# GpSimd scales two heads ahead of the norm's root work and adds the residual later in the turn

**Trace summary.** The page is one execution under the profiler, slowest core; times in us unless marked ns, Lnnn a source line. Parts: engine busy times, 40 slices in busy tenths (PEclk is TensorE's granted clock), DMA queues, the critical chain, the costliest instruction groups (busy, mean ns, idle before and its releaser), DMA issues.

```text
span 2586.9 us, 58638 instructions
## 1 busy us (share of the span) xinstructions
PE 2185.7 (84%) x18574; PEld 2101.8 (81%) x18574; DVE 1548.9 (60%) x5133; ACT 1205.5 (47%) x3994; POOL 1143.5 (44%) x2150
## 2 busy tenths in 40 slices
PE   3559888988888898888888988998888489999997
PEld 3558888888888888888888888888888478888887
DVE  3525666666566666666655666666665367666663
ACT  3324555554445545554444554554444144444443
POOL 0112344443444333444443443444433346676777
PEclk9767988898889889998888999999888689999999
DMA  9474433344343444344433344444344033333332
GB/s 197 98 202 132 112 91 93 97 102 112 91 96 98 101 110 105 94 96 100 113 91 91 100 103 113 102 97 97 98 110 112 17 64 65 68 65 63 64 66 29
DMA packets 306781, 249.27 MB, mean 96 GB/s; under 512 B 86370, under 2 KB 299457, under 8 KB 306673
## 3 DMA queue, kind: packets, MB, share of 16 engines
q1 hardware_dynamic: 249660, 217.42, 33.9%
q0 software_dynamic: 41984, 19.26, 5.7%
q10 hardware_dynamic: 15093, 12.03, 1.8%
HBM read 121.53 MB, written 108.18 MB: 89 GB/s over the span
## 4 chain that ended last, share of the span: by engine, by line
PE 65%; issue 13%; POOL 7%; DVE 6%; DMA 4%; ACT 3%; SPq 1%; POOLq 0%; DVEq 0%; ACTq 0%
PE bank L1576 60%; PE bank L1741 3%; POOL probs L791 3%; DVE zs L1498 1%; DMA bias_raw<-in_L_attn_b_qkv 1%; PE bank L1876 1%; DVE k_hl L1223 1%; POOL rs L717 1%; DVE zs L1497 1%; DMA h_res<-h_rows 1%; POOL out_rows L872 1%; DVE neg_max L1317 1%; DMA v_rows<-v_out 1%; ACT k_hl L948 1%; DMA img<-in_x 1%
## 5 line engine op out<-in xcount | busy, mean ns | idle before, releaser
L791 POOL TENSOR_TENSOR probs<-probs,row_inv 83x330 f32<-83x330 f32 x256 | 187.3, 732 | 435.4 <-DVE row_inv L1321 431.8
L1741 PE MATMUL bank<-ident,probs 83*83 83x83 f32 x1024 | 141.0, 267 | 212.7 <-POOL probs L791 200.8
L1741 PEld LDWEIGHTS bank<-ident,probs 83*83 83x83 f32 x1024 | 113.7, 173 | 238.1 <-issue 214.0
L1576 PE MATMUL bank<-pt_h,v_h 83*128 83x168 f32 (+1 forms) x1024 | 299.9, 294 | 0.5 <-issue 0.5
L1576 PE MATMUL bank<-pt_l,v_h 83*128 83x168 f32 (+1 forms) x1024 | 288.4, 283 | 0.0
L1576 PE MATMUL bank<-pt_h,v_l 83*128 83x168 f32 (+1 forms) x1024 | 288.0, 284 | 0.0
L979 ACT ACTIVATE probs<-bank,neg_max 83x165 f32<-83x165 f32 x512 | 197.9, 392 | 174.7 <-DVE neg_max L1317 173.4
L1326 DVE TENSOR_TENSOR pt_l<-bank,pt_h 83x332 fp32r<-83x332 f32 x256 | 125.5, 490 | 246.6 <-ACT pt_h L986 246.4
L986 ACT CAST pt_h<-bank 83x332 fp32r<-83x332 f32 x256 | 110.6, 432 | 339.2 <-PE bank L1741 315.4
L773 POOL DMA_INDIRECT slot_rows<-z_row,slot_i x128 | 220.4, 1722 | 40.3 <-issue 37.3
L872 POOL DMA_INDIRECT out_rows<-y_out,token_i x128 | 205.9, 1608 | 47.3 <-issue 39.2
(11 more groups left out here) (248 smaller groups left out, 8221.2 us busy)
## 6 DMA issues: line engine op xcount, KB each, us to landing
v_rows<-v_out SPq DMA_DIRECT2D x128, 288.0 KB, 2.6
v_h<-v_rows SPq DMA_DIRECT2D x128, 288.0 KB, 4.1
v_l<-v_rows SPq DMA_DIRECT2D x128, 288.0 KB, 5.4
v_rows<-v_out SPq DMA_DIRECT2D x128, 240.0 KB, 2.9
q_h<-q_h SPq DMA_DIRECT2D x32, 330.0 KB, 3.5
slot_rows<-empty_row ACTq DMA_DIRECT2D x8, 1313.0 KB
zs_in<-slot_rows SPq DMA_DIRECT2D x32, 328.2 KB
up_raw<-in_L_ffn_w SPq DMA_DIRECT2D x8, 768.0 KB, 6.1
```

The source lines that it names most:

```text
L791: nc.gpsimd.tensor_tensor(p, p, row_inv[:, g, :].unsqueeze(2).to_broadcast([T0, 2, S]), ALU.mult).then_inc(probs_ready, 1)
L1576: last = nc.tensor.matmul(dst, lhs, rhs, start=start and n == 0, stop=stop and n == len(pairs) - 1)
L1741: last = nc.tensor.transpose(probs_t_bank[0:T0, kt * SP + t * T0:kt * SP + (t + 1) * T0], probs[:, g % 3, t, kt * T0:(kt + 1) * T0], ident ...
```

**Old kernel.**

| what | before |
|---|---|
| time, median of 3 runs | 2594.05 us (2593.12 to 2598.22) |
| the profiled execution's own time | 2589.18 us |
| its span in the profile | 2586.9 us |
| TensorE busy | 2185.7 us (84%) |
| VectorE busy | 1548.9 us (60%) |
| ScalarE busy | 1205.5 us (47%) |
| GpSimd busy | 1143.5 us (44%) |
| mean granted TensorE clock | 0.89 |

**Reference program.**

```python
h = concat([tokenize(x), txt], axis=1)
def attn(x):
    q, k, v = split(x @ W_qkv + b_qkv)           # 8 heads
    p = softmax(q @ k.T, axis=-1) / sqrt(192)
    return (p @ v).reshape(b, n, 8 * 192) @ W_proj + b_proj
h = h + attn(layernorm(h))
h = h + experts(layernorm(h))                    # gate, best 2 of 8, rms norm, silu(g) * u, down
```

**Patch.** GpSimd's list in a turn is put in another order. The second head's scaling moves ahead of `ln2_scale`. `residual` moves from behind the second head to behind the sixth. The fourth head's scaling moves ahead of `rms_scale`. The seventh head's scaling moves ahead of `ln1_apply`. No instruction is added or taken away, and the other engines' lists stay as they are.

```diff
                 normed(0, i)
+                normed(1, i)
                 if follows:
                     ln2_scale(i - 1)
-                normed(1, i)
-                residual(i)
                 normed(2, i)
+                normed(3, i)
                 if follows:
                     rms_scale(i - 1)
-                normed(3, i)
                 normed(4, i)
                 if two_follow:
                     ln1_start(i + 2)
                     step(rs_polish(0))
                 normed(5, i)
+                residual(i)
+                normed(6, i)
                 if two_follow:
                     for t in range(2):
                         ln1_apply(t)
-                normed(6, i)
                 normed(7, i)
```

**Outcome.** The edit saved 9.7% of the run time.

The changed kernel took 2344.66 us (median of 4 runs, 2338.04 to 2347.63) beside 2593.59 us for the kernel before (4 runs, 2590.59 to 2598.22). The ratio is 0.9035, with a 95% interval from 0.901 to 0.9061: faster by 249 us.

The account below looks back on a forecast made before the run. TensorE was taken to set the attention turn's pace (58.98 us), except where GpSimd is late. 4.7 us idle plus 2.5 us half clock, less 0.7, gives 6.5 us; in 31 turns 202 us: 2392 us, range 2355 to 2450.

Parts of the forecast that it names:

- Second and third head: Attention turn: second head scaled at 993.3 to 994.0, turned about 994.4; third scaled by 997.4, TensorE waiting some 0.5 us.
- The half clock: Behind TensorE's gaps before the second and third heads: clock 0.50 for 5.4 us; full speed gains 2.5 us a turn.
- The idle time: TensorE's waits before the second and third heads, 2.14 and 3.31 us: about 4.7 us of idle time saved by the fourth head.
- the deduction: 0.7 us taken off a turn's gain: expert norm's root and later norm now precede heads with under a microsecond of slack.
- One turn taken for all: Attention stage: the net gain of 6.5 us read from one turn, taken for 31 turns, is 202 us.
- The way to a slower kernel: Root work and VectorE's later maximum hold third and fourth heads as before, half clock lasts longer: about 2605 us, chance 0.02.

**Why the prediction was wrong in its range, and right in its mechanism.**

**The main cause.** GpSimd works through its list in order, and the residual sum, which waits for a load from memory, stood ahead of the third head's scaling, which TensorE was waiting for. With that sum put back in its old place in the changed kernel the time was 2595.3 us, no different from the kernel before (2594.89 us beside it, 2344.66 us for the changed kernel). With that sum alone moved behind the sixth head it was 2457.91 us, 137 of the 249 us. The rest comes with the places of the two roots: with the second norm's root ahead of the second head again the changed kernel took 2442.74 us (98 us lost), with the expert norm's root ahead of the fourth head again 2382.1 us (37 us lost). The three effects do not add up (137, 98 and 37 us are more than 249), since each was measured with the rest of the list in a different order. The fourth move, the seventh head's scaling ahead of the first norm's use, was not run by itself; in the kernel before, GpSimd already stood idle 0.96 us in front of that scaling, waiting for VectorE's reciprocal.

The Trainium skill, on the page "TensorE: Matmul & The Clock Gate", in the section "Architectural detail: the array is 16× 32×32, not 1× 128×128", says that GpSimd's queue is strictly first in, first out for each of its cores. The trace agrees: before the change the third head's reciprocal was ready at 994.83 us, and its scaling began at 1001.76 us, right behind the residual sum, which had waited 4.68 us for its load.

**Second and third head: right.** Counted from the turn's first score pass, the prediction had TensorE turn the second head 7.05 us into the turn; it was 7.05 us (929.39 less 922.34). It gave a remaining wait of 0.5 us before the third head; it was 0.57 us. It put the fourth head's reciprocal 12.05 us into the turn; it was 12.09 us. The fourth head was to be turned 7.2 us earlier than before; in the turn from which the prediction read its numbers (987.35 to 1045.35 us before the change) it was 7.70 us (20.93 less 13.23).

**The half clock: right in kind, too small as a mean.** The prediction took 2.5 us a turn for it, from one stretch of 5.4 us of work in one turn. In that turn it was right: TensorE's busy time fell by 2.56 us (51.31 to 48.75). In the turn ahead of it the busy time fell by 3.83 us (52.56 to 48.73), and the mean of 19 turns before and 22 after, with as many matmuls per turn, fell by 3.25 us (51.98 to 48.73). That the short gap is enough to bring the clock down is shown by the run with only the second norm's root put back: behind one gap of 2.14 us came 6.80 us of work at 0.50, and then 0.99 again.

The same page, in "Part 1: The HAM clock gate (the "warmup" mystery)", says that the throttled clock is the default, that activity releases it, and that it has two levels, 1.2 and 2.4 GHz. The trace agrees: granted clocks of 0.50 and 1.00, the lower one in the stretch behind the gap of 2.14 us, the higher one again after 6.80 us of unbroken work.

**The idle time and the deduction: nearly right.** The prediction had 4.7 us of idle time go, and took 0.7 us off the gain because the expert norm's root and the later norm now sit ahead of other heads: 4.0 us net. TensorE's idle time fell by 4.23 us in the turn that the prediction read (6.69 less 2.46) and by 4.34 us in the mean turn (6.83 less 2.49). Some of the lead is indeed lost again, 0.92 us: between the fourth and the eighth head TensorE took 12.19 us before the change (1008.28 to 1020.47 us) and takes 13.11 us after it (935.57 to 948.68 us). The eighth head before the change, without a wait:

```profile
1020.47 0.53 PE L1741 MATMUL bank<-ident,probs 83*83 83x83 f32 x4
```

After the change TensorE waits 0.34 us there. It was not the moved work on GpSimd that held these heads: GpSimd itself waited 0.41 us before the fifth and 0.39 us before the eighth for VectorE's reciprocal. What made these reciprocals come last is not shown.

**One turn taken for all, and the first turn left out: the step that failed.** The prediction multiplied the 6.5 us read from one turn by 31 and gave the first turn nothing. For that one turn 6.5 us was nearly right, 6.79 us were measured (58.00 less 51.21). But it was a short one: its residual load held GpSimd for 4.68 us, where the mean of 31 turns was 5.26 us, and from one turn to the next the kernel before took 57.4 to 61.7 us. Taken from one start of the slot ranking on GpSimd (line 753) to another, the mean turn was 58.8 us before (445.5 to 1563.0 us, 19 turns) and 51.2 us after (449.4 to 1576.3 us, 22 turns): 7.6 us a turn, 1.1 us more than forecast, 0.75 us of it in the term for the half clock.

In the first turn the residual's load held GpSimd for 17.44 us; after the change the second turn's first scaling comes at 210.38 us, where it was 226.03 us, of which 0.86 us were there before the first turn's first scaling. That is some 15 us. At the ranking in the second turn the lead was 21.3 us (265.67 less 244.36). With 7.6 us in each of the 30 turns from there on (228 us) that makes up the 249 us. The forecast of 2392 us stood for 202 us; the missing 47 us took the time below the lower end, 2355 us.

**The way to a slower kernel** did not come about: it had the root and VectorE's later maximum hold the third and fourth head as long as before, and the waits left there are 0.57 us and none.

**What to carry to other kernels.**

On an engine that works in order, an instruction that waits for a transfer belongs behind everything that another engine is waiting for; it need only come before its result is first needed, and here four heads later was early enough. Two waits in a row on one chain don't add up: taking away the first brought nothing (2595.3 us) as long as the second was ended by an arrival of its own, and 98 us once that was gone. A gap on TensorE can be paid twice, as idle time and as slower matmuls behind it, so take the busy time of whole turns at either clock. Take the mean of many turns, since one turn gave 2.56 us where the mean was 3.25 us, and count the first turn too.

**What was not expected of the hardware.**

A gap of 2.14 us between matmuls that were otherwise dense brought the granted clock to 0.50 in the turn shown, and in that run the turn's mean was 0.94; the half clock then lasted through 6.80 us of unbroken work, so it cost more (2.48 us) than the idle time that came with the gap (0.89 us). With a gap of 1.37 us before the fourth head the clock stayed at 1.00 in one turn and had a mean of 0.97 in the next, which had the same gap; the runs don't show what tells the two apart. With the gaps at 0.57 us and less between these heads it stayed at 1.00 in every stretch of the attention turns that was looked at, from 400 to 1700 us in one stretch.
